# Part of an output projection computed early, inside the attention that feeds it

## The chip, the cores and the metric

The kernel runs on all eight cores of one Trainium2 chip. Each core takes one of eight sequences of 2048 tokens by itself, with all the weights; the cores exchange nothing. The metric is the device time of one execution in microseconds (us), that of the slowest core, as the median of several executions.

## The reference

One layer of a transformer, with hidden size 2048. `xn` is the layer-normalised `x`, and the output is `x + attention(xn) + ffn(xn)`.

```python
q, k, v = split_heads(xn @ Wq.T), split_heads(xn @ Wk.T), split_heads(xn @ Wv.T)   # 32 heads of 64
z    = q k^T / 8
lom  = where(mask, -softplus(z), 0)            # mask: keys strictly before the query
s    = (sum of lom over all later keys)
att  = where(mask, exp(log_sigmoid(z) + s), 0)
attention = (att @ v, heads joined) @ Wo.T     # Wo: 2048 x 2048
```

`ffn` is a mixture of 32 low-rank experts (the best 4 per token) plus a shared one. The change does not touch it.

## The kernel before, in words

Every engine has its own program; they meet at semaphores. The feed-forward part runs first, from the start to about 1135 us. It leaves its results in DRAM: the shared expert's in `out`, the four routed ones per token in `scr_y`. Five row-wise sources (`x` and the four quarters of `scr_y`) must still be added to `out`; GpSimd does it with 80 accumulating DRAM to DRAM transfers of 128 rows, 1 MB each (line 1316).

**The attention** goes over 16 head pairs `hp` (128 rows of features, two heads). A pair has four query tiles `qt` of 512, and a tile has `2 qt + 2` key groups `g` of 256 keys, the last group first. That makes 20 groups per pair and K = 320 in all, a list `groups[k]`. Every engine runs a loop over the step `k`, and works on different groups in it:

- TensorE, step k: `suffix(k-2)` (2 matmuls, line 721), a piece of projection, `z(k+1)` (4, line 709), `out(k-3)` (4, line 750), `carry(k-2)` (2, line 734; none for g = 0), a second piece (line 519).
- ScalarE, step k: `e_of(k)`, the exponential of z (line 863); a copy of a finished chunk, if one stands there; `y_of(k-2)`, the exponential of the suffix sums, called Y (line 877); `ln_of(k-1)` (line 870).
- VectorE, step k: `weigh(k)`, four operations that depend on each other: the cap, that is the mask or a clamp (lines 1149 to 1153), then + 1 (line 1156), a product (1158) and a sum (1162) that `ln_of(k)` takes; a copy of a finished chunk; `att(k-2)`, the product with Y (line 1171), that `out(k-2)` takes; at a tile's end `close(k-3)`, which copies `po` to `oF` (line 1176).

The first group of each tile (4 per pair) is only 256 queries wide, and the last two of each tile need the mask.

**The pieces.** Q and K of pair hp+1 are projected during pair hp: 8 chunks of 16 matmuls (128 x 512 out of 2048), in the one PSUM bank `pq`, each cut in four pieces of four. `attention_plan` gives each piece a slot; a step has two slots, and a chunk takes four of every five. The first piece of a chunk waits until the chunk before has been copied out. The copy is ScalarE's if the last piece stood in a step's slot 0, and VectorE's if in slot 1, four of each per pair. Pair 15 has no pieces.

**GpSimd** (lines 1300 to 1333) waits for half of a pair's chunks, loads the next weights `wq` or `wk` (line 1305), and then issues three of the 80 additions. It loads one quarter of Wo early, and the other three, which lie in the place of `xnF`, after the last chunk.

**The tail**: when all of `oF` is there, the output projection takes 64 tiles of 128 x 512 with 16 matmuls each (line 783). ScalarE (line 896) and VectorE (line 1196) copy them in turn to `ost`, and GpSimd adds each 128 rows, 1 MB, to `out` (line 1330), with three buffers.

```python
        for k in range(K):                     # VectorE, cut
            n = weigh(k, n)
            if (k, 1) in copies:
                copy_chunk(v, copies[k, 1])
            if k >= 2:
                att(k - 2)
```

Of the kernel before, what the change touches and what calls it, by code (L numbers as in the profile page):

```python
# [16 lines left out]
NHC = 16  # L17
# [5 lines left out]
NT = 16  # L23
# [73 lines left out]
NCHUNK = 8  # L97


def attention_plan():  # L100

    groups = [(hp, qt, g, 256 if g == 2 * qt + 1 else 0)
              for hp in range(NHC) for qt in range(NQT) for g in range(2 * qt + 1, -1, -1)]
    per = len(groups) // NHC
    slots, copies, by_vector = {}, {}, [c % 2 == 1 for c in range(NCHUNK)]
    for hp in range(1, NHC):
        for c in range(NCHUNK):
            for part in range(4):  # L110
                s = 5 * c + part - (hp > 1)
                slots[(hp - 1) * per + s // 2, s % 2] = (hp, c, part)
            copies[(hp - 1) * per + s // 2, s % 2] = hp * NCHUNK + c
            by_vector.append(s % 2 == 1)
    return groups, slots, copies, by_vector
# [80 lines left out]
def build_program():  # L196
# [31 lines left out]
    t_wo = [None] + [sb(f"wo{i}", [128, NHC * QT], BF16, s_wo123) for i in range(1, 4)]  # L228
# [90 lines left out]
    t_wo[0] = sb("wo0", [128, NHC * QT], BF16, s_at)  # L319
# [5 lines left out]
    t_y = [sb(f"y{i}", [128, 2 * QT], BF16, s_a2) for i in range(2)]  # L325
    t_q[0], t_k[0] = sb("q0", [128, S], BF16, s_a2), sb("k0", [128, S], BF16, s_a2)
# [24 lines left out]
    s_acc = [sem(f"added{i}") for i in range(2)]  # L351
# [64 lines left out]
    groups, slots, copies, chunk_by_vector = attention_plan()  # L416
# [72 lines left out]
    def tensor_program(pe):  # L489
# [18 lines left out]
        def piece(hp, c, part):  # L508
            n = hp * NCHUNK + c
            i, nt = divmod(c, 4)  # L510
            if part == 0:
                if n == 0:
                    pe.wait_ge(*v_copied(63))
                else:
                    pe.wait_ge(*chunk_copied(n - 1))
                if nt == 0:
                    pe.wait_ge(s_w[i], 16 * (hp + 1))
            for hc in range(4 * part, 4 * part + 4):
                mm = pe.matmul(chunk_bank(n), t_w[i][:, hc * 128:(hc + 1) * 128],  # L519
                               t_xnF[:, hc * S + nt * QT: hc * S + (nt + 1) * QT],  # L520
                               start=(hc == 0), stop=True, skip_group_check=(hc != 0))
            if part == 3:
                mm.then_inc(s_pf, 1)
# [33 lines left out]
        for item in order:  # L557
# [136 lines left out]
            elif item[0] == "P":  # L694
                piece(0, item[1], item[2])


        def z(k):
            hp, qt, g, c0 = groups[k]
            par = hp % 2  # L700
            if qt == 0 and g == 1:
                for n in (NCHUNK * (hp + 1) - 1, NCHUNK * (hp + 1) - 2):
# [54 lines left out]
        for k in range(K + 3):  # L757
# [17 lines left out]
        for n in range(64):  # L775
# [6 lines left out]
            for hc in range(NHC):  # L782
                mm = pe.matmul(bank[n % 4], t_oF[:, hc * S + tc * 128: hc * S + tc * 128 + 128],  # L783
                               t_wo[ft][:, hc * QT:(hc + 1) * QT],
                               start=(hc == 0), stop=True, skip_group_check=(hc != 0))
# [3 lines left out]
    def scalar_program(act):  # L789
# [91 lines left out]
        for k in range(K + 2):  # L881
# [6 lines left out]
            if 1 <= k <= K:  # L888
                ln_of(k - 1)

# [20 lines left out]

    def copy_chunk(eng, n):

        hp, c = divmod(n, NCHUNK)
        eng.wait_ge(s_pf, n + 1)
        if c < 4:
# [54 lines left out]
    def vector_program(v):  # L971
# [167 lines left out]
        def weigh(k, n):  # L1139
            hp, qt, g, c0 = groups[k]  # L1140
            e = t_e[k % 4][:].rearrange("p (x q) -> p x q", x=4)
            eA = t_e[k % 4][:].rearrange("p (h t q) -> p h t q", h=2, t=2)[:, :, 0, c0:]
            eB = t_e[k % 4][:].rearrange("p (h t q) -> p h t q", h=2, t=2)[:, :, 1, c0:]
            pr = t_p[:].rearrange("p (h q) -> p h q", h=2)[:, :, c0:]
            v.wait_ge(s_e, k + 1)
            if g >= 2 * qt:
                cap = t_cap[:].rearrange("p (t q) -> p t q", t=2).unsqueeze(1).to_broadcast([128, 2, 2, 256])
                ec = t_e[k % 4][:].rearrange("p (h t q) -> p h t q", h=2, t=2)[:, :, :, c0:c0 + 256]
                ins = v.tensor_tensor(ec, ec, cap, op=ALU.min)
                if c0 == 0:  # L1150
                    ins = v.tensor_scalar(e[:, :, 256:QT], e[:, :, 256:QT], EXPCAP, None, op0=ALU.min)  # L1151
            else:
                ins = v.tensor_scalar(t_e[k % 4][:], t_e[k % 4][:], EXPCAP, None, op0=ALU.min)  # L1153
            ins.then_inc(s_vec, 1); n += 1
            v.wait_ge(s_vec, n)
# [43 lines left out]
    def gpsimd_program(g):  # L1199
# [100 lines left out]
        passes = [dx] + [d_y[k * S:(k + 1) * S, :] for k in range(4)]  # L1300
        nacc = 0
        for hp in range(1, NHC):
            for i, name in enumerate(("WqT", "WkT")):
                g.wait_ge(s_pf, (hp - 1) * NCHUNK + 4 * i + 4)
                g.dma_start(t_w[i][:], dr[name][hp * 128:(hp + 1) * 128, :]).then_inc(s_w[i], 16)
                if hp == 1 and i == 0:
                    continue
                if hp == 1:
                    feed_forward_stored(g)
                for _ in range(3):  # L1310
                    if nacc == 5 * NT:
                        break
                    a, r = divmod(nacc, NT)
                    if r == 0 and a:
                        g.wait_ge(s_acc[(a - 1) % 2], 16 * NT * ((a - 1) // 2 + 1))
# [122 lines left out]
```

## Time and profile before

| | |
|---|---|
| time, median of 3 runs | 2632.14 us (2630.02 to 2636.56) |
| the profiled execution's own time | 2658.51 us |
| its span, slowest core (core 3) | 2657.0 us; the other cores 2584.8 to 2627.1 us |
| busy, share of the span | TensorE 78%, VectorE 63%, ScalarE 62%, GpSimd 18% |
| feed-forward part | to about 1135 us |
| attention | from about 1135 to 2419 us |
| tail (output projection) | from 2419.8 us, 223.4 us of matmuls, then the last addition |

"Busy" is the time in which an engine works on an instruction; an instruction's time is from its start to the moment that its result is written. Two independent instructions of VectorE or ScalarE overlap a little, so the spacing of two starts says more of an engine's pace than the durations do. The granted clock (PEclk) is TensorE's, 1.00 being 2.4 GHz.

### The profile page before, as it was taken

How to read it: one execution, taken by the hardware profiler on the slowest of the kernel's cores; microseconds unless marked ns; L12 is line 12 of the kernel's file. 1: busy time of each engine (PE TensorE's matmuls, PEld its weight loads, DVE VectorE, ACT ScalarE, POOL GpSimd, SP SyncE). 2: the span in 40 equal slices, each digit the busy share in tenths (PEclk: the TensorE clock that was granted, in tenths of full speed). 3: DMA queues.
4: the chain of work that ended last, by engine and by line, in shares of the span. 5: the costliest groups of instructions: out<-in, count | busy, mean ns of one | idle time of the engine just before them, and what ended most of it. 6: DMA issues, size and time to landing. Idle time of an engine off the chain costs nothing.

```text
span 2657.0 us, 42565 instructions; the slowest of 8 cores (2584.8 to 2657.0 us)
## 1 busy us (share of the span) xinstructions
PE 2062.4 (78%) x12324; PEld 920.5 (35%) x12324; DVE 1683.1 (63%) x2754; ACT 1640.9 (62%) x1916; POOL 478.2 (18%) x536
## 2 busy tenths in 40 slices
PE   2897865777477776678888888888888888868997
PEld 1542323444244444322222222222222222213443
DVE  3644533444344444388998989899899899893010
ACT  2634313555355555488888888888888888883000
POOL 2014311444344444201001000011000000000000
PEclk9898997999899999899999999999999999978999
DMA  9636338877867889477675575565566550041444
GB/s 209 220 89 145 128 106 187 199 195 188 181 159 169 185 211 205 133 119 117 99 119 91 85 119 96 88 111 91 93 106 105 92 103 17 9 95 32 70 74 79
DMA packets 129404, 326.71 MB, mean 123 GB/s; under 512 B 64088, under 2 KB 84856, under 8 KB 103440
## 3 DMA queue, kind: packets, MB, share of 16 engines
q0 software_dynamic: 65568, 260.86, 51.8%
q1 hardware_dynamic: 63616, 63.12, 7.8%
q8 instruction: 113, 1.85, 0.3%
q14 instruction: 107, 0.88, 0.1%
HBM read 452.47 MB, written 237.14 MB: 260 GB/s over the span
## 4 chain that ended last, share of the span: by engine, by line
PE 41%; DVE 24%; issue 15%; ACT 10%; DMA 6%; SPq 2%; another core or an unknown queue 1%; DVEq 1%; POOL 0%; ACTq 0%; POOLq 0%
PE zp L783 8%; DVE e L1171 6%; PE pL L502 6%; PE pq L519 5%; ACT e L863 5%; DVE e L1158 4%; DVE e L1153 3%; DVE p L1156 3%; PE po L750 3%; PE pL L636 2%; ACT yst L964 2%; PE zp L709 2%; PE pq L689 2%; PE po L689 2%; SPq L1344 2%
## 5 line engine op out<-in xcount | busy, mean ns | idle before, releaser
L863 ACT ACTIVATE e<-zp 128x2048 bf16<-128x2048 f32 (+1 forms) x320 | 547.0, 1709 | 82.8 <-PE po L750 73.3
L1103 DVE TENSOR_TENSOR gu<-g,zp 128x512 bf16<-128x512 bf16 x376 | 244.4, 652 | 427.0 <-ACT g L837 255.1
L1171 DVE TENSOR_TENSOR e<-e,y 128x2048 bf16<-128x2048 bf16 (+1 forms) x320 | 355.5, 1111 | 2.9 <-ACT y L877 2.6
L877 ACT ACTIVATE y<-pL 128x1024 bf16<-128x1024 f32 (+1 forms) x320 | 300.9, 940 | 25.9 <-PE pL L721 25.6
L837 ACT ACTIVATE g<-zp 128x512 bf16<-128x512 f32 x376 | 213.5, 569 | 167.1 <-PE zp L609 69.3
L870 ACT ACTIVATE sp<-sp 128x1024 bf16<-128x1024 bf16 (+1 forms) x320 | 312.6, 977 | 1.7 <-DVE sp L1162 1.7
L750 PE MATMUL po<-e,vtok 128*64 128x512 bf16 (+1 forms) x1280 | 190.9, 373 | 99.1 <-DVE e L1171 71.6
L502 PE MATMUL pL<-wv,xnF 128*128 128x512 bf16 x896 | 227.6, 388 | 44.9 <-DMA wv<-WvT 22.7
L519 PE MATMUL pq<-xnF,wq 128*128 128x512 bf16 x960 | 254.5, 389 | 7.2 <-DMA wq<-WqT 6.2
L519 PE MATMUL pq<-xnF,wk 128*128 128x512 bf16 x960 | 247.8, 381 | 0.0
L709 PE MATMUL zp<-q,k 64*128 64x512 bf16 (+1 forms) x1280 | 184.3, 365 | 76.9 <-ACT e L863 61.1
L1158 DVE TENSOR_TENSOR e<-e,p 128x1024 bf16<-128x1024 bf16 (+1 forms) x320 | 204.4, 639 | 35.1 <-DVE p L1156 2.3
L1162 DVE TENSOR_TENSOR sp<-e 128x1024 bf16<-128x1024 bf16 (+1 forms) x320 | 204.4, 639 | 34.0 <-DVE e L1158 0.5
L783 PE MATMUL zp<-wo,oF 128*128 128x512 bf16 x1024 | 223.4, 382 | 1.4 <-DVE oF L1176 1.4
L721 PE MATMUL pL<-sp,tri 128*128 128x512 bf16 (+1 forms) x640 | 183.4, 369 | 35.9 <-ACT sp L870 35.9
L964 ACT ACTIVATE yst<-po,xt 128x512 f32<-128x512 f32 x142 | 97.7, 688 | 123.6 <-PE po L689 78.9
L734 PE MATMUL pL<-sp,comp 128*128 128x512 bf16 (+1 forms) x512 | 143.6, 363 | 21.2 <-ACT y L877 21.2
L1196 DVE COPY ost<-zp 128x512 f32<-128x512 f32 x32 | 22.1, 692 | 202.6 <-PE zp L783 202.6
L1156 DVE TENSOR_SCALAR p<-e 128x1024 bf16<-128x1024 bf16 (+1 forms) x320 | 128.2, 401 | 34.4 <-DVE e L1151 0.5
L964 ACT ACTIVATE yst<-pq,xt 128x512 f32<-128x512 f32 x146 | 100.4, 688 | 74.3 <-PE pq L689 39.9
L896 ACT ACTIVATE ost<-zp 128x512 f32<-128x512 f32 x32 | 19.1, 597 | 205.4 <-PE zp L783 205.4
L783 PEld LDWEIGHTS zp<-wo,oF 128*128 128x128 bf16 x1024 | 100.6, 98 | 124.5 <-issue 5.2
(185 smaller groups left out, 2944.5 us busy)
## 6 DMA issues: line engine op xcount, KB each, us to landing
out<-scr_y POOLq DMA_DIRECT2D x64, 1024.0 KB, 14.9
yst<-x SPq DMA_DIRECT2D x16, 1024.0 KB, 6.6
out<-yst SPq DMA_DIRECT2D x16, 1024.0 KB
out<-x POOLq DMA_DIRECT2D x16, 1024.0 KB, 16.0
out<-ost POOLq DMA_DIRECT2D x16, 1024.0 KB, 7.8
wv<-WvT POOLq DMA_DIRECT2D x4, 2048.0 KB
scr_v<-vst SPq DMA_DIRECT2D x64, 128.0 KB
wq<-WqT POOLq DMA_DIRECT2D x16, 512.0 KB
```

Source lines behind the costliest of these rows:

```text
L502: mm = pe.matmul(v_bank(n), t_xnF[:, hc * S + m * 128: hc * S + m * 128 + 128], t_wv[:, hc * 512:(hc + 1) * 512], start=(hc == 0), stop=Tr ...
L519: mm = pe.matmul(chunk_bank(n), t_w[i][:, hc * 128:(hc + 1) * 128], t_xnF[:, hc * S + nt * QT: hc * S + (nt + 1) * QT], start=(hc == 0), s ...
L709: mm = pe.matmul(bank[2 * hs + ab][:, c0:QT], t_k[par][p0:p0 + 64, g * 256 + ab * 128:g * 256 + ab * 128 + 128], t_q[par][p0:p0 + 64, qt * ...
L750: mm = pe.matmul(po.ap()[64 * hs:64 * hs + 64, c0:QT], v, t_e[k % 4][:, 1024 * hs + 512 * ab + c0:1024 * hs + 512 * ab + QT], start=fresh, ...
L783: mm = pe.matmul(bank[n % 4], t_oF[:, hc * S + tc * 128: hc * S + tc * 128 + 128], t_wo[ft][:, hc * QT:(hc + 1) * QT], start=(hc == 0), st ...
L863: act.activation(t_e[k % 4][:].rearrange("p (x q) -> p x q", x=4)[:, :, c0:], zp.ap().rearrange("p (x q) -> p x q", x=4)[:, :, c0:], AF.Ex ...
L870: act.activation(sp, sp, AF.Ln, bias=1.0).then_inc(s_n, 1)
L877: act.activation(t_y[k % 2][:].rearrange("p (t q) -> p t q", t=2)[:, :, c0:], pL.ap().rearrange("p (t q) -> p t q", t=2)[:, :, c0:], AF.Ex ...
L964: eng.activation(dst, bank[b], AF.Copy, scale=wt).then_inc(s_ringa, 1)
L1103: v.tensor_tensor(t_gu[k % 4][:, 0:W], t_g[k % 4][:, 0:W], bank[U_BANK[k % 2]][:, 0:W], op=ALU.mult).then_inc(s_gu, 1)
L1158: v.tensor_tensor(eB, eB, pr, op=ALU.mult).then_inc(s_vec, 1); n += 1
L1171: v.tensor_tensor(e, e, y, op=ALU.mult).then_inc(s_att, 1)
```

## The change

The output projection of head pairs 0 to 5 (6 of the 16 matmuls of each of the 64 tiles) is computed in the attention of pairs 6 to 15, as 64 further chunks ("O") of 6 matmuls in two pieces of three. A step now has three slots: 0 and 2 are the former two, and slot 1 lies between `out(k-3)` and `carry(k-2)`. Pairs 0 to 5 use slots 0 and 2 as before. Pairs 6 to 14 run 8 Q/K chunks and 6 O chunks in slots 0, 1 and 2 (58 of 60 slots spanned, 44 pieces), pair 15 runs 10 O chunks. A chunk that ends in slot 0 or 1 is copied by ScalarE (after `e_of(k)`, or at the end of its step), one that ends in slot 2 by VectorE at the end of its step. That makes 4 and 4 copies per pair in pairs 0 to 5, 9 by ScalarE and 5 by VectorE in pairs 6 to 14, and 7 and 3 in pair 15. An O chunk is copied to one of three float buffers `stg` and added to `out` by a 256 KB transfer. The tail keeps 10 matmuls per tile.

VectorE's step is reordered: cap of k, product with Y of k-2, the other three operations of k, chunk copy, close.

The 80 additions are now issued one per Q/K chunk (8 per pair, pairs 0 to 9), ordered so that four row blocks get all five sources before the next four, and each waits for the one four before it. The weights of pairs 0 to 5 of Wo come by 8 loads to two buffers, and all four remaining parts of Wo after the last Q/K chunk.

```diff
+EARLY = 6
 def attention_plan():
+    for h in range(NHC):
+        first, c, s = len(chunks), 0, 0
+        if h < EARLY:
+            for c in range(NCHUNK):
+                place(("Q", h + 1, c), h * per, (0, 2), 5 * c - (h > 0), 4)
+        else:
+            for kind in "QQQOQOQOQOQOQO" if h < NHC - 1 else "OOOOOOOOOO":
+                if kind == "Q":
+                    place(("Q", h + 1, c), h * per, (0, 1, 2), s, 4)
+                    c += 1
+                    s += 5
+                else:
+                    place(("O", early), h * per, (0, 1, 2), s, 2)
+                    early += 1
+                    s += 3 if h < NHC - 1 else 5
...
 # TensorE, step k
             if k >= 3:
                 out(k - 3)
+            if (k, 1) in slots:
+                piece(*slots[k, 1])
             if 2 <= k < K + 2:
                 carry(k - 2)
-            if (k, 1) in slots:
-                piece(*slots[k, 1])
+            if (k, 2) in slots:
+                piece(*slots[k, 2])
...
 # tail
-            for hc in range(NHC):
+            for hc in range(EARLY, NHC):
...
 # ScalarE, end of step k
             if 1 <= k <= K:
                 ln_of(k - 1)
+            if (k, 1) in copies:
+                copy_chunk(act, copies[k, 1])
...
 # VectorE, step k
             if k < K:
-                n = weigh(k, n)
-            if (k, 1) in copies:
-                copy_chunk(v, copies[k, 1])
+                n = cap(k, n)
             if 2 <= k < K + 2:
                 att(k - 2)
+            if k < K:
+                n = combine(k, n)
+            if (k, 2) in copies:
+                copy_chunk(v, copies[k, 2])
...
 # GpSimd
+        def add_source(n):
+            block, a, r = n // 20, n % 20 // 4, n % 4
+            tc = 4 * block + r
+            if n >= 4:
+                g.wait_ge(s_acc[r], 16 * (n // 4))
+            g.dma_start(dout[tc * 128:(tc + 1) * 128, :], sources[a][tc * 128:(tc + 1) * 128, :],
+                        accum_op=ALU.add, max_dma_last_dim=8192).then_inc(s_acc[r], 16)
+
+        def add_early(j):
+            ft, tc = early_tile(j)
+            g.wait_ge(*chunk_copied(o_chunk[j]))
+            g.wait_ge(s_acc[tc % 4], 16 * 5 * (tc // 4 + 1))
+            g.dma_start(dout[tc * 128:(tc + 1) * 128, ft * QT:(ft + 1) * QT], t_stg[j % 3][:],
+                        accum_op=ALU.add).then_inc(s_stg[j % 3], 16)
```

## Rows read from the trace of the kernel before

**Rows 1.** Busy time by engine, granted clock, DMA share of stretches; core 3.
```profile
core 3: us, PE busy (x) PEld busy (x) DVE busy (x) ACT busy (x) POOL busy (x), PEclk, DMA share, GB/s
1770.00:1850.00 80.00, 65.85 (x360) 23.50 (x360) 72.81 (x114) 70.14 (x65) 6.91 (x9) 1.00 0.59 99
...
2249.00:2330.00 81.00, 67.69 (x362) 23.91 (x360) 72.67 (x114) 70.54 (x66) 0.60 (x2) 0.98 0.07 14
2330.00:2410.00 80.00, 51.20 (x238) 13.13 (x239) 72.76 (x112) 70.04 (x63) 1.53 (x3) 0.79 0.38 79
...
2470.00:2520.00 50.00, 50.00 (x233) 22.63 (x232) 5.53 (x8) 4.18 (x7) 2.54 (x3) 1.00 0.40 72
```

**Rows 2.** Timeline, GpSimd's loads of wk: the second and the last of 15.
```profile
1209.30 0.58 POOL L1305 DMA_DIRECT2D wk<-WkT  x1 [36.48 <-PE pq L519]
...
2249.44 0.55 POOL L1305 DMA_DIRECT2D wk<-WkT  x1 [39.59 <-PE pq L519]
```

**Rows 3.** Groups of VectorE instructions, 1135 to 2419: busy, mean ns, idle before.
```profile
L1171 DVE TENSOR_TENSOR e<-e,y 128x2048 bf16<-128x2048 bf16 x256 | 311.7, 1218 | 2.9 <-ACT y L877 2.6
...
L1156 DVE TENSOR_SCALAR p<-e 128x1024 bf16<-128x1024 bf16 x256 | 109.3, 427 | 27.6 <-DVE e L1151 0.5
...
L1149 DVE TENSOR_TENSOR e<-e,cap 128x1024 bf16<-128x1024 bf16 x127 | 87.0, 685 | 21.3 <-ACT e L863 21.2
```

**Rows 4.** Timeline of one full-width step: start, duration, engine, line, idle before.
```profile
1602.52 0.69 DVE L1153 TENSOR_SCALAR e<-e 128x2048 bf16<-128x2048 bf16 x1
...
1602.56 0.61 PE L709 MATMUL zp<-q,k 64*128 64x512 bf16 x4 [0.31 <-ACT e L863]
...
1603.10 0.62 PE L750 MATMUL po<-e,vtok 128*64 128x512 bf16 x4
...
1603.32 0.43 DVE L1156 TENSOR_SCALAR p<-e 128x1024 bf16<-128x1024 bf16 x1
...
1603.66 0.60 PE L734 MATMUL pL<-sp,comp 128*128 128x512 bf16 x2
1603.85 0.69 DVE L1158 TENSOR_TENSOR e<-e,p 128x1024 bf16<-128x1024 bf16 x1
...
1604.10 1.03 PE L519 MATMUL pq<-xnF,wk 128*128 128x512 bf16 x4
1604.14 1.90 ACT L863 ACTIVATE e<-zp 128x2048 bf16<-128x2048 f32 x1
1604.65 0.69 DVE L1162 TENSOR_TENSOR sp<-e 128x1024 bf16<-128x1024 bf16 x1
...
1604.96 0.59 PE L721 MATMUL pL<-sp,tri 128*128 128x512 bf16 x2
...
1605.26 1.22 DVE L1171 TENSOR_TENSOR e<-e,y 128x2048 bf16<-128x2048 bf16 x1
1605.39 1.03 PE L519 MATMUL pq<-xnF,wk 128*128 128x512 bf16 x4
1605.90 1.05 ACT L877 ACTIVATE y<-pL 128x1024 bf16<-128x1024 f32 x1
...
1606.39 0.69 DVE L1153 TENSOR_SCALAR e<-e 128x2048 bf16<-128x2048 bf16 x1
1606.81 1.10 ACT L870 ACTIVATE sp<-sp 128x1024 bf16<-128x1024 bf16 x1
...
1607.75 1.92 ACT L863 ACTIVATE e<-zp 128x2048 bf16<-128x2048 f32 x1
```

**Rows 5.** Timeline, ScalarE's copy of a chunk and the Y behind it.
```profile
1418.05 0.60 ACT L928 ACTIVATE k<-pq 128x512 bf16<-128x512 f32 x1 [0.82 <-PE pq L519]
1418.55 1.02 ACT L877 ACTIVATE y<-pL 128x1024 bf16<-128x1024 f32 x1
```

**Rows 6.** Waits, 1135 to 2335: us in total, times, longest.
```profile
ACT q L921 <- PE pq L519: 34.8, 29, 1.9
```

**Rows 7.** DMA issues: KB each, median us from issue to landing.
```profile
out<-ost POOLq DMA_DIRECT2D x16, 1024.0 KB, 7.8
```

More of the change, by code:

```diff
@@ L106, in attention_plan, with place @@
     per = len(groups) // NHC
[L107 to L115, printed above, removed]
+    chunks = [("Q", 0, c) for c in range(NCHUNK)]
+    by_vector = [c % 2 == 1 for c in range(NCHUNK)]
+    slots, copies, ranges, early = {}, {}, [], 0
+    def place(chunk, k, pos, s, parts):
+        n = len(chunks)
+        for part in range(parts):
+            slots[k + (s + part) // len(pos), pos[(s + part) % len(pos)]] = (n, part)
+        last = s + parts - 1
+        copies[k + last // len(pos), pos[last % len(pos)]] = n
+        chunks.append(chunk)
+        by_vector.append(pos[last % len(pos)] == 2)
+    for h in range(NHC):
[13 more added lines that the diff above has]
+                    s += 3 if h < NHC - 1 else 5
+        ranges.append(range(first, len(chunks)))
+    return groups, chunks, slots, copies, by_vector, ranges
 GAP = 10
@@ L227, in build_program @@
     s_wo123 = ExitStack()
-    t_wo = [None] + [sb(f"wo{i}", [128, NHC * QT], BF16, s_wo123) for i in range(1, 4)]
+    t_wo = [sb(f"wo{i}", [128, (NHC - EARLY) * QT], BF16, s_wo123) for i in range(4)]
     s_wo123.close()
@@ L318, in build_program @@
     t_oF = sb("oF", [128, NHC * S], BF16, s_at)
-    t_wo[0] = sb("wo0", [128, NHC * QT], BF16, s_at)
+    t_woh = [sb(f"woh{i}", [128, EARLY * QT], BF16, s_at) for i in range(2)]
     s_a2 = ExitStack()
@@ L325, in build_program @@
     t_y = [sb(f"y{i}", [128, 2 * QT], BF16, s_a2) for i in range(2)]
+    t_stg = [sb(f"stg{i}", [128, QT], F32, s_a2) for i in range(3)]
     t_q[0], t_k[0] = sb("q0", [128, S], BF16, s_a2), sb("k0", [128, S], BF16, s_a2)
@@ L350, in build_program @@
     s_wo = [sem(f"wo_loaded{i}") for i in range(4)]
-    s_acc = [sem(f"added{i}") for i in range(2)]
+    s_acc = [sem(f"added{i}") for i in range(4)]
+    s_woh = [sem(f"early_wo_loaded{i}") for i in range(2)]
+    s_stg = [sem(f"early_out_added{i}") for i in range(3)]
     s_ost = [sem(f"out_added{i}") for i in range(3)]
@@ L415, in build_program @@
     NINIT = 24
-    groups, slots, copies, chunk_by_vector = attention_plan()
+    groups, chunks, slots, copies, chunk_by_vector, chunk_ranges = attention_plan()
+    q_chunk = {c[1:]: n for n, c in enumerate(chunks) if c[0] == "Q"}
+    o_chunk = {c[1]: n for n, c in enumerate(chunks) if c[0] == "O"}
     K = len(groups)
@@ L506, in v_piece, with piece @@
                 mm.then_inc(s_vf, 1)
-        def piece(hp, c, part):
-            n = hp * NCHUNK + c
-            i, nt = divmod(c, 4)
+        def piece(n, part):
+            chunk = chunks[n]
             if part == 0:
@@ L1327, in gpsimd_program @@
+        for i in range(3):
+            g.wait_ge(s_stg[i], 16 * len(range(i, 64, 3)))
         for tc in range(NT):
```

135 lines of the change are left out of this document (90 added, 45 removed).

## The prediction

> **What bounds the kernel now.** I read the stretches first [rows 1]. In the tail TensorE is busy without a break at granted clock 1.00; VectorE and ScalarE have a tenth of the work. There TensorE is the bound, and each matmul taken out shortens the kernel. In a pair's attention VectorE is busy 72.8 of 80 us, ScalarE 70, TensorE 66: three engines near full, so I looked for the one that never waits. The loads of wk, one per pair, are 1040.1 us apart over 13 pairs [rows 2]: a pair takes 80.0 us. The groups of VectorE [rows 3] show almost no waiting for others: 2.9 us for Y in all 256 full products, 21.2 us for e in 16 pairs, which I take as 1.3 per pair. So VectorE has 78.7 us of its own pace per pair, and it is the bound.
>
> The timeline gives the pace of a full step [rows 4], read from start to start. VectorE: cap to + 1 0.80 us, + 1 to product 0.53, product to sum 0.80, sum to product with Y 0.61, that to the next cap 1.13; together 3.87. An operation that needs the one just before starts 0.11 after its end; one that doesn't starts 0.08 before it. ScalarE: e 1.76, Y 0.91, ln 0.94, together 3.61. TensorE: z 0.54, out 0.56, carry 0.44, a piece 0.86 (result after 1.03), suffix 0.43.
>
> **The tail.** 64 x 6 = 384 matmuls go. 233 take 50 us there [rows 1], 0.2146 each: **-82.4 us**. What could be late next is the addition of 128 rows. Four tiles of 10 matmuls come every 8.6 us, and a transfer lands in 7.8 [rows 7], with three buffers, so it stays hidden; if landings rose to 9 it would cost 16 x 0.4 = 6 us. The copies (two per engine in 8.6 us) stay hidden. The loads of Wo after the last Q/K chunk have a whole pair's time to land, as before. The drain of the last steps gets 1 us shorter, as the product comes ahead of the three operations: -1.
>
> **VectorE's new order, own pace.** The product with Y now stands between cap and + 1, which no longer follow each other: cap takes 0.61 instead of 0.80, so 0.19 less per step, 3.8 per pair (a full step 3.68). Chunk copies on VectorE at 0.60 each: none more in pairs 0 to 5, one more in 6 to 14 (+0.6), three in pair 15 (+1.8). Own pace: 74.9, 75.5 and 74.3 us (pair 15 had no copies: 76.3 before).
>
> The Trainium skill's page "VectorE: DVE Perf Modes", section Terms, has a pipeline flush after every operation, the next starting only when the pipe is empty. The rows differ: the product with Y starts 0.08 us ahead of the sum's end.
>
> **What the new order costs.** Before, the product asked for Y 2.7 us after the cap's start; now it does after 0.61. But Y stands behind e, a chunk copy and ScalarE's own wait for that chunk. I walk one step, with cap(k) at 0 and each hop between engines at 0.1 (as cap's end to + 1's start, 0.11; 0.14 into TensorE, my estimate). The sum of k-1 is done at 0.08. ln(k-1) starts at 0.18, e(k+1) at 1.12, Y(k-1) at 2.87, and the product may start at 3.99. It is wanted at 3.68 + 0.61 = 4.29. So ScalarE has 0.30 us to spare, and can't run further ahead, because ln waits for the sum.
>
> *Copy in slot 0, pairs 0 to 5.* TensorE: z(k+1) at -0.54, out 0.00, carry 0.56, piece 1.00, suffix 1.86, last piece 2.29. The copy starts at 3.41, Y at 3.91 (copy 0.50, [rows 5]), the product at 5.03: VectorE waits 0.74. The same walk in the old order has the copy waiting 0.94 us for the piece; the rows have 0.82 in one case [rows 5] and 1.2 in the mean of 29 [rows 6]. So the walk can be trusted to some tenths. It comes four times per pair: 0.9, 0.5, 0.7, 0.7. Besides, behind a half-width group VectorE's step is 0.7 shorter while ScalarE still has full-width work; the product is then 0.37 late, twice more per pair. Sum 3.7 us.
>
> *Copy in slot 0 behind a full step, pairs 6 to 14.* A piece in slot 1 puts all behind it 0.86 later: copy 4.27, Y 4.77, product 5.89, a wait of 1.60. Three of the five such copies stand so (steps 1, 7 and 15 of the pair: 1.8, 1.8, 1.5); the other two follow O pieces, and cost 0.3 or nothing. *Copy in slot 1*: the piece starts at 0.56, the copy 1.68, e(k+1) 2.18, so the next cap comes at 4.16 instead of 3.68, and its product 0.28 later still: 0.76, or 0.55 for an O chunk. Of four, two fall before a half-width e or in a masked step, which covers them; the others cost 0.7 and 1.0. Steps with pieces in slots 1 and 2 delay suffix, and so Y, by 0.3; most have a copy or a close of VectorE beside them that covers it, one hasn't. Sum 7.4 us per pair. Pair 15, with few pieces: 3.3.
>
> TensorE itself: a full step has 1.97 us of attention. Over a pair I estimate 34, and 35 of pieces (32 x 0.86 and 12 x 0.64), 69 of some 83 us. Three Q pieces in a step make 4.55, above VectorE's 3.68, but such steps are single. Its clock was 1.00 or 0.98 in the pairs with pieces, and 0.79 in pair 15, where it had the least to do [rows 1]; more work there doesn't lower it.
>
> **Transfers.** Six additions and the weights fill 0.59 x 80 = 47 us of the DMA engines per pair, a pair without additions 6 [rows 1]: 6.7 us per 1 MB addition. Now eight per pair up to pair 9: 60 us. In pairs 6 to 9 six additions of 256 KB are added. From SBUF, 1 MB took 0.40 x 13.8 = 5.5 us [rows 1], a quarter is 1.4; bounds 1.4 and 5.5. With the loads of Wo 71 of 83 us at the low bound: hidden. A weights load stands behind at most a few additions and is wanted 40 us later; the wait of a chunk copy for `stg` is for an addition issued about 30 us before. Cost zero, with that cover.
>
> **Sum.** Pairs 0 to 5: 74.9 + 3.7 = 78.6 against 80.0, six times: -8.4. Pairs 6 to 14: 75.5 + 7.4 = 82.9, nine times: +26.1. Pair 15: 77.6 against some 77.1: +0.5. Tail -82.4, drain -1. Together **-65.2 us**. From the profiled execution's 2658.5 that gives 2593. It stands 26.4 above the median, 1%; the stages concerned are alike on all cores, so I take the same difference off the median: 2632.1 - 65.2 = **2567 us**.
>
> **The rivals.**
>
> 1. *The waits for Y are half of what I walked* (46 us less: **2521**). For it: the walk starts each case from ScalarE's latest allowed state, and VectorE is sometimes later through a copy, which covers a wait. Against: the walk reproduces the old waits. With none at all it would be 2475.
> 2. *The waits are half as large again* (+46: **2613**): one late step makes the next late, as three engines are near full. For it: TensorE at 69 of 83 us in program order. Against: after a wait ScalarE and TensorE have caught up in the next step, in my walk.
> 3. *Slower.* Every one of ScalarE's 9 copies in pairs 6 to 14 costs what the worst does, 1.8 us, because its piece is always late: 16.2 per pair instead of 7.4, nine times +79: **2646**. It decides from about 16 us of waiting per pair on, or 89 us per pair in place of 80. For it: the order on ScalarE is fixed, and it waits at the copy. Against: only three copies have three full slots ahead.
> 4. *DMA engines fill up in pairs 6 to 9.* With 256 KB at the high bound, 5.5 us, a pair has 96 us of transfers; GpSimd falls behind, copies wait for `stg`, and four pairs take 96: +52, **2619**. Against: bytes, not transfers, set the tail's price. The Trainium skill's page "DMA: Bandwidth & Descriptors", in its rules for kernel authors, wants 1 MiB per transfer and small ones joined; by its fit in the section on the anatomy of a DMA one of 256 KB would take an estimated 2.6 us, and by that the DMA engines would still fit.
> 5. *The new order saves only the gap*, 0.11 us per step, as an independent operation too starts after the other's end: 26 us less, **2593**. Against it are the starts 0.08 before an end [rows 4]. This is what the flush rule of the page named above would give.
>
> **Chances.** Forecast 0.43, rival 1 0.22, rival 2 0.17, slower 0.08, DMA 0.04, gap only 0.06. The range takes in the forecast with its errors, most of rivals 1 and 2, and rival 5: 2500 to 2620. 0.3% (about what a measurement can tell here) is 8 us. Faster by more: all but rival 3 and the upper part of 2 and 4, 0.88; within 0.05; slower 0.07.
>
> **What would show it.** Matmuls of the tail 640, over in about 138 us. Pairs 0 to 5 at 78 to 79 us, pairs 6 to 14 at about 83, by the loads of wk. VectorE's idle time ahead of + 1 (34 us over both widths) gone. The wait of the product with Y for line 877, 2.9 us before, at about 60 to 90 in total; that of ScalarE's chunk copies for TensorE above 1 us each in slot 0. Waits for `stg` none. The forecast is wrong if pairs 6 to 14 take under 79 or over 87 us; the step at fault is then the walk for Y. If the tail keeps over 150 us, a transfer paces it.

## The result and the profile after

The kernel became slower. The changed kernel takes 2719.78 us, the median of four executions (2713.71 to 2745.38); the kernel before, on the same chip, takes 2634.35 (median of four). The ratio is 1.0341, 95% interval 1.0278 to 1.0403. I had forecast 2567 us, with a range up to 2620. The sign was wrong. Every ratio and every lowest time here is of executions outside a slower state, in which the cores of one die show a lower granted clock and the time is some per cent longer.

Where the time went is read from four stretches, each between two instructions that both traces have: GpSimd's load of wk at the end of pair 0, the one at the end of pair 13, and the tail's first matmul.

| stretch | before, core 3 | after, core 7 | difference | forecast |
|---|---|---|---|---|
| up to the end of pair 0 | 1209.3 | 1177.2 | -32.1 | -1.4 |
| pairs 1 to 13 | 1040.1 | 1186.3 | +146.2 | +16.2 |
| from there to the tail's first matmul | 170.4 | 194.2 | +23.8 | +3.4 |
| tail and drain | 237.2 | 155.7 | -81.5 | -83.4 |
| span | 2657.0 | 2713.5 | +56.5 | -65.2 |

Of the first line, 28.4 us lie ahead of the attention and of anything that the change touches: GpSimd's first load of wk stands at 1129.12 before and at 1100.70 after. The other 3.7 us are pair 0, which takes 76.5 us in place of 80.2. The profiled execution of before was 26 us above its median and the one of after is not, so the 28.4 us are a difference between two executions. Without them the change costs 84.9 us, close to the 85.4 of the medians. The tail gave what was forecast. Pairs 1 to 15 took back 150 us more than forecast.

Timeline of after, the loads of wk on core 7, at the ends of pairs 0, 1, 2 and 13:

```profile
1177.23 1.04 POOL L1378 DMA_DIRECT2D wk<-WkT  x1 [7.81 <-PE pq L548]
1255.56 0.57 POOL L1378 DMA_DIRECT2D wk<-WkT  x1 [10.00 <-PE pq L548]
1369.30 0.57 POOL L1378 DMA_DIRECT2D wk<-WkT  x1 [9.98 <-PE pq L548]
...
2363.55 0.56 POOL L1378 DMA_DIRECT2D wk<-WkT  x1 [6.33 <-PE pq L548]
```

Pair 1 takes 78.3 us and pair 2 takes 113.7. All thirteen intervals, worked out from the same loads (from pair 6 on the load stands some pieces ahead of the pair's end, so interval 6 comes out about 3 us short and the stretch behind interval 13 as much too long):

```
pair            1     2      3     4     5     6     7      8      9      10    11    12    13
after, core 7   78.3  113.7  81.2  79.9  98.2  81.1  104.2  107.5  106.4  84.2  83.8  83.8  83.8
before, core 0  79.5  79.5   80.6  79.6  81.2  79.6  80.8   79.8   81.3   78.7  79.5  80.6  79.8
```

Long pairs stand only where GpSimd still issues additions of 1 MB, which now end in pair 9. Pairs 10 to 13, with early output tiles but no such additions, take 83.8 to 84.2, about 1 us above the forecast's 82.9. Waits of after, core 7, 1135 to 2560 (total, times, longest), show what the long pairs wait for:

```profile
DVE e L1243 <- ACT y L921: 94.5, 85, 5.1
ACT e L907 <- PE po L792: 87.4, 21, 31.5
...
PE po L792 <- DMA vtok<-scr_v: 79.4, 5, 31.4
...
ACT stg L978 <- DMA out<-stg: 30.7, 5, 14.5
```

Five waits of TensorE for `vtok`, the pair's values, cost 79.4 us (65 to 89 on the eight cores); the kernel before has none. Waits for `stg`, which I had put at none, cost ScalarE 30.7 us, and VectorE 7.2 more. One of them, of 14.5 us, stands in pair 15 behind the four loads of Wo, and is most of the third line of the table. The timeline of after at one such place shows three engines in a row behind one load:

```profile
1306.32 0.64 PE L792 MATMUL po<-e,vtok 128*64 128x256 bf16 x4 [31.45 <-DMA vtok<-scr_v]
...
1307.06 1.88 ACT L907 ACTIVATE e<-zp 128x2048 bf16<-128x2048 f32 x1 [31.50 <-PE po L792]
...
1308.89 0.69 DVE L984 TENSOR_SCALAR q<-pq 128x512 bf16<-128x512 f32 x1 [30.57 <-PE pq L548]
```

So the 87.4 us that ScalarE waits for line 792 are the same time, seen one engine later. They aren't a second loss. Nor is TensorE's lower granted clock a cause of its own: it reads 0.56, near the lower of its two levels, in the 31 us of this wait, 0.81 in the 9 us behind it, and then 1.00. The stretches of after, core 7 (the last column is GB/s moved), are to be held against [rows 1]:

```profile
core 7: us, PE busy (x) PEld busy (x) DVE busy (x) ACT busy (x) POOL busy (x), PEclk, DMA share, GB/s
1450.00:1530.00 80.00, 66.01 (x362) 23.11 (x360) 71.41 (x113) 69.97 (x65) 7.74 (x10) 1.00 1.00 114
1814.00:1921.00 107.00, 80.09 (x396) 27.50 (x392) 72.41 (x114) 72.22 (x69) 14.03 (x17) 0.90 0.98 121
2112.00:2196.00 84.00, 73.91 (x400) 26.42 (x396) 72.19 (x115) 72.28 (x70) 6.98 (x10) 1.00 0.29 48
```

Before, six additions per pair kept the DMA engines busy for 0.59 of the time at 99 GB/s. Eight per pair keep them busy all the time, at only 114. The share rose by 0.41 and the rate by 15 GB/s. The DMA issues of after (KB each, median us to landing), under the row of the kernel before, where the addition had 14.9:

```profile
out<-scr_y POOLq DMA_DIRECT2D x64, 1024.0 KB, 14.9
...
out<-scr_y POOLq DMA_DIRECT2D x64, 1024.0 KB, 29.5
...
out<-stg POOLq DMA_DIRECT2D x64, 256.0 KB, 4.2
out<-ost POOLq DMA_DIRECT2D x16, 1024.0 KB, 8.7
```

The theory that I took into the experiments: eight additions of 1 MB per pair, instead of six, ask for more than the transfers get per pair; the `vtok` load, which is issued one pair (80 us) ahead, comes late. The rivals: the new order on VectorE or the early tiles cost the time; only the small packets of `vtok` suffer, in their own queue; or the place of the additions within a pair matters, not their number.

### The profile page after: what moved, and what is told of

Same layout as the page of the kernel before. It is cut to its first block, busy times and chain, and to the rows that moved or that the text cites. A ratio compares the mean times of both kernels' runs of the same rounds, so it can differ in the third digit from the quotient of the medians.

```text
span 2713.5 us, 43242 instructions; the slowest of 8 cores (2655.6 to 2713.5 us)
## 1 busy us (share of the span) xinstructions
PE 2075.5 (76%) x12324; PEld 915.2 (34%) x12324; DVE 1673.4 (62%) x2766; ACT 1665.9 (61%) x1968; POOL 535.0 (20%) x608
## 2 busy tenths in 40 slices
DMA packets 139777, 346.69 MB, mean 128 GB/s; under 512 B 65239, under 2 KB 86007, under 8 KB 113807
## 4 chain that ended last, share of the span: by engine, by line
PE 42%; DMA 17%; issue 13%; ACT 11%; DVE 10%; another core or an unknown queue 3%; SPq 1%; DVEq 0%; POOL 0%; ACTq 0%; POOLq 0%
PE pq L548 9%; DMA out<-stg 6%; PE pL L529 5%; PE zp L827 5%; ACT e L907 5%; PE zp L751 3%; DMA we<-WeT,widx 3%; PE po L792 3%; DVE e L1230 2%; PE pL L763 2%; ACT y L921 2%; PE pL L678 2%; DMA scr_y<-yst,xt 2%; PE pL L776 2%
## 5 line engine op out<-in xcount | busy, mean ns | idle before, releaser
L907 ACT ACTIVATE e<-zp 128x2048 bf16<-128x2048 f32 (+1 forms) x320 | 545.1, 1703 | 96.7 <-PE po L792 87.4
L548 PE MATMUL pq<-xnF,wk 128*128 128x512 bf16 x960 | 253.9, 388 | 18.7 <-ACT stg L978 14.0
L792 PE MATMUL po<-e,vtok 128*64 128x512 bf16 (+1 forms) x1280 | 191.0, 376 | 99.4 <-DMA vtok<-scr_v 79.4
L763 PE MATMUL pL<-sp,tri 128*128 128x512 bf16 (+1 forms) x640 | 180.8, 365 | 32.3 <-ACT sp L914 32.1
L1220 DVE TENSOR_SCALAR e<-e 128x2048 bf16<-128x2048 bf16 x192 | 131.8, 687 | 46.8 <-ACT e L907 46.8
L1398 POOL DMA_DIRECT2D out<-stg x64 | 55.3, 865 | 533.3 <-ACT stg L978 353.1
L1367 POOL DMA_INDIRECT scr_y<-yst,xt x96 | 97.7, 1017 | 236.4 <-ACT yst L1029 220.1
L827 PE MATMUL zp<-wo,oF 128*128 128x512 bf16 x640 | 140.4, 383 | 1.4 <-DVE oF L1248 1.4
L1391 POOL DMA_DIRECT2D out<-scr_y x64 | 53.4, 834 | 433.4 <-PE pq L548 433.3
## 6 DMA issues: line engine op xcount, KB each, us to landing
out<-scr_y POOLq DMA_DIRECT2D x64, 1024.0 KB, 29.5
```

The lines of the kernel that those rows point to most:

```text
L763: mm = pe.matmul(bank_L[hs][:, c0:QT], t_tri[:], sp[:, 512 * hs + c0:512 * hs + QT], start=c0 > 0, stop=True, skip_group_check=c0 == 0)
L792: mm = pe.matmul(po.ap()[64 * hs:64 * hs + 64, c0:QT], v, t_e[k % 4][:, 1024 * hs + 512 * ab + c0:1024 * hs + 512 * ab + QT], start=fresh, ...
L907: act.activation(t_e[k % 4][:].rearrange("p (x q) -> p x q", x=4)[:, :, c0:], zp.ap().rearrange("p (x q) -> p x q", x=4)[:, :, c0:], AF.Ex ...
```

## The experiments

Each experiment ran together with the kernel before, on one chip, and its ratio is to that kernel; where there were too few executions for a ratio, the lowest times of the two are compared. The cuts of code leave out lines.

**e1: no additions of the sources.** The output then lacks the residual x and the experts' parts that these 80 transfers add.

```diff
-                    if nacc < 5 * NT:
-                        g.wait_ge(s_pf, n + 1)
-                        add_source(nacc)
-                        nacc += 1
```

The early tiles' waits for these transfers go too.

> The changed kernel without the 80 additions of x and scr_y to the output (so its output lacks x and the routed experts); all else as it is. Transfers as the cause: no wait for vtok or for the stg buffers is left, pairs 0 to 5 take 79 to 80.5 us and pairs 6 to 9 the 83.8 that pairs 10 to 13 take already, the attention some 135 us less than its 1443, the kernel about 2580 us. The denser order of the engines as the cause (waits for transfers only fill time that is lost anyway): pairs 6 to 9 stay above 95 us and the kernel above 2670.

Lowest 2603.12 against 2639.26 before: -36 us. I had expected about 2580 us, some 55 less. Pairs 1 to 5 take 80.0 to 81.4 us in the mean, by core, and pairs 7 to 13 take 83.9. No wait for `vtok` is left. Stretches of e1, core 5:

```profile
1422.00:1503.00 81.00, 67.37 (x360) 23.45 (x360) 70.72 (x112) 69.15 (x64) 0.65 (x2) 0.98 0.11 21
1919.00:2003.00 84.00, 73.55 (x396) 26.36 (x394) 71.82 (x114) 72.25 (x69) 7.02 (x9) 1.00 0.29 48
```

An early pair without additions moves 21 GB/s x 81 us = 1.7 MB, and one with early tiles 48 x 84 = 4.0 MB. The six early tiles and their weights thus take (0.29 - 0.11) x 84 = 15 us of the DMA engines, 2.5 per tile; the forecast had bounded it by 1.4 and 5.5 and taken 1.4. Waits of e1 in pairs 1 to 5 give the price of the new order there, 5.4 us per pair where I had walked 3.7:

```profile
DVE e L1243 <- ACT y L921: 26.8, 26, 1.8
```

**e2: the kernel before, with only GpSimd's new issue of additions**, one after each Q/K chunk, no order and no early tile changed.

```diff
-                for _ in range(3):
-                    if nacc == 5 * NT:
-                        break
...
+            if nacc < 5 * NT:
+                g.wait_ge(s_pf, n + 1)
+                add_source(nacc)
```

> The kernel before with nothing but the new issue of the 80 additions: one per Q/K chunk, eight per pair, four rows by five sources, each waiting for the one four before it. Transfers as the cause: DMA share 0.95 or more in pairs 0 to 9, vtok late at several pair boundaries by 15 to 30 us each, the kernel 2680 to 2720 us. If the early output projection or the new order of the engines is needed for the loss: 2625 to 2645 us.

Ratio 1.0333 (1.0274 to 1.0392). This one edit makes the kernel before as much slower as the whole change did. Core 1, two neighbouring loads of wk, and its waits:

```profile
1211.37 0.57 POOL L1303 DMA_DIRECT2D wk<-WkT  x1 [10.01 <-PE pq L519]
...
1330.39 0.57 POOL L1303 DMA_DIRECT2D wk<-WkT  x1 [9.98 <-PE pq L519]
```

```profile
PE po L750 <- DMA vtok<-scr_v: 101.9, 4, 37.7
```

Again a pair of 119.0 us, again behind `vtok`; the pairs after the last addition take 79.3 to 80.4.

**e3: the kernel before, with only VectorE's new order.**

```diff
-                n = weigh(k, n)
-            if (k, 1) in copies:
-                copy_chunk(v, copies[k, 1])
+                n = cap(k, n)
             if 2 <= k < K + 2:
                 att(k - 2)
+            if k < K:
+                n = combine(k, n)
+            if (k, 1) in copies:
+                copy_chunk(v, copies[k, 1])
```

> The kernel before with only VectorE's step reordered (cap, product with Y of k-2, the other three, chunk copy). My walk: own pace 3.8 us less per pair, waits for Y of 3.7 us less the 1.3 waited before: 78.6 us per pair, 15 times -1.4, so about 2612 us, with 50 to 60 us of waits of the product for line Y in total. If the new order saves the whole 3.8 and the waits stay away: 2575. If the waits are larger than walked: 2634 or more.

Ratio 0.9976 (0.9900 to 1.0053). Thirteen pairs on core 1, 1140.57 to 2200.97, take 81.6 us each, 1.6 more than before, where the walk had said 78.6. The wait for Y, 2.6 us before [rows 3], is now:

```profile
DVE e L1178 <- ACT y L877: 76.1, 77, 2.4
```

Outside these thirteen pairs it gains a little: pair 0 takes 77.0 us in place of 80.1 on the same core, and from the last load of wk to the tail's first matmul it is 165.6 in place of 170.4 on core 3, with pair 15, which has no chunk copies, in it. In sum the new order gains nothing with two slots per step: its own pace is shorter, but in pairs 1 to 13 the waits for Y eat more than that.

**e4: the changed kernel, with VectorE's old order.**

```diff
                 n = cap(k, n)
-            if 2 <= k < K + 2:
-                att(k - 2)
-            if k < K:
                 n = combine(k, n)
             if (k, 2) in copies:
                 copy_chunk(v, copies[k, 2])
+            if 2 <= k < K + 2:
+                att(k - 2)
```

> The changed kernel with VectorE's step in the old order (cap and the three operations, chunk copy, product with Y). Transfers as the cause of the loss: still above 2690 us, with the waits for vtok and stg. The pairs 10 to 13, which have no additions, tell the price of the order: own pace 79.3, and Y has 2 us more room, so 80.5 to 82 us instead of 83.8 by my walk; 86 or more if the new order was needed to keep TensorE fed.

Lowest 2751.45 against 2639.26. Pairs 11 to 13 take 87.8 us on every core, 4.0 more than with the new order, and not the lower figure that I expected. Waits of e4, 2045 to 2396:

```profile
PE po L792 <- DVE e L1243: 25.1, 24, 1.4
...
ACT q L986 <- PE pq L548: 19.9, 12, 1.7
```

These waits suggest why, though no run takes the parts of it apart. With three slots TensorE has little to spare. In the old order the product with Y ends late in the step, `out` behind it starts late, and the piece and the chunk's copy after that. So the new order is worth nothing with two slots per step, and 4 us per pair with three.

**e5: six additions per pair in the changed kernel**, after three of four Q/K chunks. The early tiles had to come in blocks of 4 row tiles, with 16 loads of their weights instead of 8.

```diff
-                    if nacc < 5 * NT:
+                    if nacc < 5 * NT and c % 4 != 3:
```

> The changed kernel with the additions at six per pair, as before the change (after three of four Q/K chunks, evenly spaced), and the early tiles taken in blocks of four row tiles, so that their sources are there in time (the early weights then take 16 loads instead of 8). The rate of additions as the cause: DMA share 0.75 to 0.9 in the pairs with additions, vtok in time or at most 10 us late in all, pairs 6 to 9 at 84 to 86 us, 2600 to 2630 us on a chip where the kernel before takes 2634. Even spacing as the cause (an addition always in flight): vtok late as before, above 2680.

Ratio 1.0023 (0.9960 to 1.0087): of the 3.4% nearly all is gone, though I had expected a little under 1 and at most 10 us of waits for `vtok`. Pairs 1 to 5 take 78.3 to 83.2. Later pairs, with early tiles too, take 83.7 to 98.6, for six additions, six tiles and the doubled weights fill the pair again. Stretch and wait of core 2:

```profile
2012.00:2096.00 84.00, 73.89 (x399) 26.51 (x397) 72.13 (x114) 72.31 (x70) 12.38 (x15) 1.00 0.95 117
```

```profile
PE po L792 <- DMA vtok<-scr_v: 26.8, 5, 7.4
```

**e6: the `vtok` loads of pairs 2 to 15 issued by GpSimd**, in the same queue as the additions.

```diff
-            sp.wait_ge(s_o, PER * (hp - 1))
-            load_vtok(hp)
+                if n == chunk_ranges[h][2] and 1 <= h < NHC - 1:
+                    g.wait_ge(s_o, PER * h)
+                    for t in range(2):
+                        g.dma_start(t_vtok[(h + 1) % 2]...
```

> The changed kernel with the vtok loads of pairs 2 to 15 issued by GpSimd, into the queue of the additions, instead of by SyncE into its own. vtok late because its 256-byte packets take turns with those of the additions: the wait for vtok (65 to 89 us over the cores) goes to under 10, the waits for stg (31 to 47) stay, 2640 to 2665 us. vtok late because the DMA engines as a whole are short of time: still over 40 us of waits for vtok, over 2680.

Lowest 2712.29 against 2628.69, no gain. TensorE no longer waits for `vtok`; the waits of core 1, 1135 to 2560, have moved:

```profile
POOL out L1395 <- DMA out<-scr_y: 263.5, 26, 18.8
...
DVE e L1247 <- ACT y L925: 110.0, 78, 9.1
...
ACT stg L982 <- DMA out<-stg: 79.7, 7, 22.6
```

```profile
1522.00:1612.00 90.00, 68.95 (x362) 23.58 (x362) 73.17 (x115) 72.08 (x66) 9.67 (x13) 0.95 1.00 116
```

The stretch above is pair 5. Pairs 3 to 5 take 90.6, 90.9 and 90.2 us on this core, evenly, in place of one long pair now and then; on the other cores the same pairs take 83 to 95, and pair 6 takes 111 to 119 on all. A load of `vtok` lands in 37.5 us here (DMA issues of core 1, 1340 to 1612), with an addition at 45.2:

```profile
out<-scr_y POOLq DMA_DIRECT2D x19, 1024.0 KB, 45.2
...
vtok<-scr_v POOLq DMA_DIRECT2D x6, 256.0 KB, 37.5
```

In the changed kernel the load of pair 2's values, issued at 1189.84, is awaited until 1306.32: 116 us. So the rival of the small packets was half right. It is the load in its own queue, of 256-byte packets, that comes so late, and in GpSimd's queue, in larger ones (packets under 512 bytes fall from 65,239 to 36,568), it comes in time. But this gains nothing, as the additions, the weights and `stg` are then late instead. As the cause of the lost time the rival falls.

**e7: the kernel before, four additions per burst instead of three**, so eight per pair in the old places.

```diff
-                for _ in range(3):
+                for _ in range(4):
```

> The kernel before with four additions instead of three behind each half pair: eight per pair, in the old order and in the old bursts. The rate as the cause: DMA share 0.85 or more to pair 9, vtok late, 2680 to 2720 us, as in the run with the new issue. The new issue as the cause (one per chunk, four rows by five sources): 2630 to 2650 us, DMA share 0.8.

Ratio 1.0246 (1.0168 to 1.0323), `vtok` waits again, landing of an addition 40.4 us. Core 3, a stretch with such a wait in it:

```profile
1500.00:1580.00 80.00, 54.61 (x293) 19.10 (x291) 59.60 (x93) 56.78 (x54) 7.32 (x9) 0.91 0.97 115
```

So the loss comes with the number per pair. What the place adds is at most the difference to e2's 1.0333, and the two intervals overlap.

**e8: plain copies instead of additions.** The output then holds the last source copied to a row, and not the sum of the five.

```diff
-                        accum_op=ALU.add, max_dma_last_dim=8192)
+                        max_dma_last_dim=8192)
```

> The changed kernel with the 80 additions as plain copies (the output then lacks all but the last source and the early part stays in it only where it comes later). A plain copy reads one and writes one, an addition reads two and writes one. Traffic to memory as the limit: a copy takes two thirds of an addition, DMA share 0.7 or less in pairs 0 to 9, vtok in time, about 2600 us. The DMA engines' own time per packet as the limit: share 0.95 and vtok late as now, 2700 us or more.

2605.27, one execution, against the lowest of 2628.69. No wait for `vtok`; the landing is 8.0 us in place of 29.5:

```profile
out<-scr_y POOLq DMA_DIRECT2D x64, 1024.0 KB, 8.0
```

Eight transfers of 1 MB fit if each reads once and writes once. An addition has to read two and write one. In the stretch 1800 to 1880 the eight cores moved 139 to 153 GB/s at shares of 0.72 to 0.85, more than in any such stretch with additions read here. It is not the adding itself that is slow: a core alone makes additions at 206 GB/s, as the next section shows.

**e9: the 80 additions spread over all pairs**: 39 up to pair 5, 41 in pairs 6 to 14, and an early tile waits only for the last transfer on its own rows.

```diff
+                    q = (hp - 1) * NCHUNK + c + 1
+                    due = 39 * q // 48 if q <= 48 else 39 + 41 * (q - 48) // 72
-                    if nacc < 5 * NT:
+                    if nacc < due:
```

> The changed kernel with the 80 additions spread over all 15 pairs with Q/K chunks (39 up to pair 5, 41 from pair 6 to 14), and an early tile's addition waiting only for the last transfer on its rows instead of for all five sources; the early tiles in the order of the change, 8 loads of weights. The demand on the DMA engines as the cause: with 6.5 MB per pair, then 4.6 MB and six tiles, the share stays under 0.85, no waits for vtok over 5 us in all, pairs 0 to 5 at 81.4 us and 6 to 14 at 84, the kernel 35 to 45 us under the kernel before (ratio 0.983 to 0.987). If the small transfers of the early tiles are the costly ones: pairs 6 to 14 above 88 us and a ratio of 1.0.

Ratio 0.9908 (0.9857 to 0.9959), where I had expected 0.983 to 0.987. No `vtok` wait; on cores 0 to 3 pairs 1 to 5 take 78.3 to 82.8 and pairs 7 to 13 take 83.8 to 84.2. The landing is 11.3 us:

```profile
out<-scr_y POOLq DMA_DIRECT2D x64, 1024.0 KB, 11.3
```

On these cores one wait of ScalarE for `stg`, of 19 to 29 us, is left, in pair 15, behind the four loads of Wo.

**e10: e9, with VectorE's old order in pairs 0 to 5.**

```diff
+            if k < EARLY * PER:
+                n = combine(k, n)
+                if (k, 2) in copies:
+                    copy_chunk(v, copies[k, 2])
             if 2 <= k < K + 2:
                 att(k - 2)
```

> The same, with VectorE's old order in pairs 0 to 5 and the new one from pair 6 on. The new order costs 1.4 us per pair where there are two slots (80.0 against 81.4) and gives 3.9 where there are three (87.7 against 83.8), by the runs before: 8 us less than the run with the new order throughout, ratio 0.980 to 0.984 to the kernel before. If the order matters only together with the transfers: no difference to the run before it.

Ratio 0.9899 (0.9810 to 0.9988), not the 0.980 to 0.984 that I had expected. Pairs 1 to 5 take 78.2 to 81.1; the difference from e9 is too small for these ratios.

**e11: e10, with the loads of Wo apart**: the first at the start of pair 15, the others behind the early tiles 55, 57 and 59.

```diff
-                for ft in range(4):
-                    load_wo(g, ft)
+                load_wo(g, 0)
...
+                    if j in (55, 57, 59):
+                        load_wo(g, (j - 53) // 2)
```

> The run before it (additions spread, old order in pairs 0 to 5) with the four loads of Wo of pair 15 no longer issued in one piece ahead of the early tiles' additions: one at the start of the pair, the others behind the 2nd, 4th and 6th of the ten chunks. The loads in one queue ahead of small additions as the cause of the one long wait for stg (14 to 28 us on the cores, 18.0 on the slowest): it goes to under 3 us, the attention is 15 to 18 us shorter, ratio 0.982 to 0.985. If the engine program of pair 15 is what is slow, and the wait only fills a gap: no change from 0.990, and another wait takes its place. The tail could start late by the last load: then a wait of line 827 for Wo shows.

Ratio 0.9856 (0.9755 to 0.9958), profiled execution 2596.23: faster than both kernels, at the edge of what I had expected. Stretches and wait for `stg` of core 0:

```profile
1140.00:1220.00 80.00, 65.91 (x353) 23.75 (x358) 73.09 (x113) 68.98 (x65) 7.22 (x9) 0.98 0.75 101
1700.00:1784.00 84.00, 72.68 (x391) 26.52 (x398) 72.03 (x114) 72.27 (x70) 10.32 (x13) 1.00 0.83 115
2230.00:2314.00 84.00, 72.85 (x390) 26.56 (x397) 72.19 (x114) 72.13 (x69) 10.58 (x13) 1.00 0.74 98
```

```profile
ACT stg L978 <- DMA out<-stg: 3.2, 2, 2.0
```

## Why the prediction was wrong, by its steps

**The tail, -82.4, and the drain, -1: right.** 640 matmuls are left, 140.4 us in place of 223.4, and the stretch from the first of them to the end is 81.5 us shorter, as the last copy and addition take 1.5 us more. The drain, from the start of the last exponential e to the tail's first matmul, went from 14.3 to 13.6 us. The additions of 128 rows stayed hidden: landing 8.7 where 7.8 was read and 9 was the limit.

**VectorE's own pace and the waits for Y: mechanism right, size too low.** In e1, where nothing else disturbs, pairs 1 to 5 take 80.0 to 81.4 against 78.6, and pairs 7 to 13 take 83.9 against 82.9. Pair 0 takes 76.2 to 77.6, less than forecast. Together some 14 to 22 us over pairs 0 to 14, and one `stg` wait of 13.6 in pair 15 of e1 beside them; this is about why e1 saves 36 us and not 65. The waits for Y come to 78.2 us in e1, within the 60 to 90 forecast, and VectorE's idle time ahead of + 1 is gone. In pairs 6 to 14 the walk (7.4 per pair) was good: e1 has 20.2 us of waits for Y and 9.9 for e in four later pairs, 7.5 each. In pairs 0 to 5 it was 5.4 instead of 3.7. I hadn't asked whether the new order pays at all with two slots. By e3 it does not. Three sums of the prediction slip a little: the waits listed for pairs 0 to 5 add up to 3.5 and not 3.7, rival 3's 16 us of waiting make 91 to 92 us per pair and not 89, and the price of an addition from its own figures is 6.9 and not 6.7. None of them changes the outcome.

**Transfers: "Cost zero, with that cover". This is the step that failed**, and it accounts for the sign. It failed in three ways.

*The price was read at one load and used at another.* The 6.7 us per addition came from stretches at 0.59. In the stretch of after at 1.00 it is (1.00 x 80 - 0.11 x 81) / 8 = 8.9 us, with e1's row at 0.11 as the base; the same sum for [rows 1] is (0.59 x 80 - 8.9) / 6 = 6.4. In bytes it is plainer. A pair with its six additions moved 99 x 80 = 7.9 MB, less 1.7 of base makes 1.04 MB per addition. Eight make 10.0 MB, and at the 114 GB/s of the saturated stretch they take 88 us, in a pair of 80. The changed kernel's pairs 1 to 5 have a mean of 90.3 on core 7 and of 87.6 to 91.2 on the eight cores, and three even pairs of e6 took 90 to 91. With the early tiles of e1 (2.3 MB more) 12.3 MB at 121 GB/s take 102 us; pairs 7 to 9 took 104 to 107 on core 7, and 99 to 106 in the mean on each of the eight.

*A reader was left out.* I named the loads of weights and `stg` as covered, and never `vtok`, whose load is in SyncE's queue, has one pair of lead, and stands behind nothing in the code. It shares the DMA engines with the additions, and was up to 31 us late on core 7 and up to 36 on core 3.

*The shared limit stood in the trace of before, and I had not looked at other cores.* Rival 4 had the mechanism, DMA engines full, but for pairs 6 to 9 only, with `stg` as the wait, at 0.04 and 2619 us. It begins in pairs 1 and 2, with no early tile in them. The first two loads of the early tiles' weights, 1.5 MB, do stand in pair 2 (1256.66), but e2 has the same long pair without them. Over the 13 pairs, the additions cost 44 us in pairs 1 to 5 and 66 in pairs 6 to 9 (intervals of core 7 less those of e1's core 5: 451.3 - 5 x 81.4, and 399.2 - 333.0), 110 of the 130 us missed there. The forecast's size for an early tile, 1.4 us of the DMA engines, was too low as well: 2.5 with its weights, in e1.

What limits the rate can be read in the kernel before. Two stretches of 10 us, the first on core 6 while core 7 moved nothing, the second on cores 2 and 3 together:

```profile
core 6: us, PE busy (x) PEld busy (x) DVE busy (x) ACT busy (x) POOL busy (x), PEclk, DMA share, GB/s
1780.00:1790.00 10.00, 8.46 (x47) 3.15 (x47) 9.16 (x15) 8.22 (x10) 0.62 (x1) 1.00 1.04 215
...
core 7: us, PE busy (x) PEld busy (x) DVE busy (x) ACT busy (x) POOL busy (x), PEclk, DMA share, GB/s
1780.00:1790.00 10.00, 8.50 (x47) 3.05 (x46) 9.16 (x15) 8.51 (x8) 0.00 (x0) 1.00 0.00 0
```

```profile
core 2: us, PE busy (x) PEld busy (x) DVE busy (x) ACT busy (x) POOL busy (x), PEclk, DMA share, GB/s
1780.00:1790.00 10.00, 7.96 (x46) 2.93 (x44) 9.27 (x14) 8.31 (x9) 2.66 (x3) 1.00 0.88 106
...
core 3: us, PE busy (x) PEld busy (x) DVE busy (x) ACT busy (x) POOL busy (x), PEclk, DMA share, GB/s
1780.00:1790.00 10.00, 7.57 (x44) 2.80 (x44) 9.27 (x16) 9.62 (x11) 0.00 (x0) 1.00 1.03 151
```

Over all stretches of 10 us from 1200 to 2240 in which a core's share is 0.9 or more, it moves 206 GB/s in the mean while its neighbour (0 with 1, 2 with 3, and so on) has a share under 0.1 (some 145 stretches), and 127 while the neighbour has 0.9 or more (54, of which 44 are of cores 2 and 3). With cores further apart the split is far smaller (201 and 175 for core numbers that differ by 2, 180 and 171 by 4). The trace of e3 has it on other cores too: 209 GB/s in 153 stretches with an idle neighbour, 130 in the 10, of cores 4 to 7, with a busy one. Each core's times count from its own start, so this takes the cores to have started together, which so clear a split bears out. So two neighbours share one limit. In the kernel before each had bursts, and they mostly missed each other. With eight additions per pair every core is at it nearly all the time, and gets 110 to 122 GB/s, all eight of them alike (the stretch 1820 to 1900 of after: 119 to 122).

The Trainium skill's page "HBM Reference", section "Specifications (TRN2)", has the two cores of a pair share a memory domain, some 358 GB/s for each when both stream. The traces agree with the sharing. As to the size, an estimate: eight additions with two reads and one write of 1.05 MB each, and 1.7 MB of other loads, in 88 us make 305 GB/s, 85% of that figure. No row measures the second read: the profile's own account of memory traffic is the same for e8's plain copies as for the additions. And by the same count the 54 stretches above would come to 381 GB/s per core, over that figure, so the size is not settled.

**Rival 5**, that only the gap between dependent operations is saved, did not occur. Timeline of after, VectorE in pair 12:

```profile
2153.42 0.69 DVE L1220 TENSOR_SCALAR e<-e 128x2048 bf16<-128x2048 bf16 x1
2154.02 0.69 DVE L1243 TENSOR_TENSOR e<-e,y 128x1024 bf16<-128x1024 bf16 x1
2154.62 0.42 DVE L1228 TENSOR_SCALAR p<-e 128x1024 bf16<-128x1024 bf16 x1
```

The product starts 0.60 us after the cap, and so 0.09 before the cap's end, and the + 1 starts as far behind it, 0.60 us after the product. VectorE's idle time ahead of + 1, 27.6 us for the full width before [rows 3], is none:

```profile
L1228 DVE TENSOR_SCALAR p<-e 128x1024 bf16<-128x1024 bf16 x251 | 105.6, 421 | 0.0
```

**Rivals 1, 2 and 3** were about the waits in this order. e1 puts the time without the additions near 2600, between the forecast and rival 2. Rival 3's mechanism, late pieces that cost 16 us of waiting per pair, did not occur: e1's pairs 7 to 13 take 83.9 and not 91. Only its side, slower, was right, for another reason.

**Left open.** That the pair's memory is the limit, and not something else that neighbours share, is argued from the traces and e8; no kernel ran with the additions on one core of a pair only. That the number of additions per pair is what costs the time is shown by e1, e2, e7 and e9. How much e11 has over e9 is not resolved by intervals that overlap.

## What to carry to other kernels

Price a transfer at the load that it will meet. A busy share of DMA engines is no store of free time: share and GB/s are read together, and on all cores, for a neighbour's bursts may set the rate; then bytes per period are divided by the rate at which every core is saturated. Moving work earlier moves its prerequisites too: here the early output tiles needed additions sooner, eight per pair instead of six, and that cost more than the whole tail gave. Where a queue gets fuller, go through every load that shares the engines, those of small packets in other queues first, and note by how much each is ahead of its use. With the same 80 additions spread evenly, the same change is 0.9% faster than before (e9), not 3.4% slower, and with two more edits 1.4% (e11).

## What the runs showed of the hardware that I had not expected

- Adding 1 MB from memory to memory takes 6.4 us of a core's 16 DMA engines at a share of 0.59 and 8.9 at 1.00; its landing goes from 14.9 to 29.5 us, and to 40.4 in bursts of four (e7).
- One core moves 206 GB/s of additions while its neighbour is idle, 110 to 122 when all eight are busy; plain copies of the same blocks moved 139 to 153 with engines at 0.72 to 0.85 (e8).
- A saturated stretch slows a load in another queue, issued by another engine: `vtok`, 0.5 MB in 256-byte packets, was awaited until 116 us after its issue. In the additions' queue its transfers landed in 37.5 us, but the kernel was no faster (e6).
- VectorE's order of operations is worth 4 us per pair with three slots of TensorE's work per step (e4) and nothing, in sum, with two (e3).
